# Attention with expert tiles inside it: staging, unit order and the first values of a block in a fused attention and mixture-of-experts kernel

## The chip, the cores and the metric

The kernel runs on one core of a Trainium2 chip. The metric is the device time of one execution in microseconds. The kernel before took 1174.25 us (median of 3 runs, 1170.03 to 1174.77).

## The reference

```python
x = x + attn(layernorm(x))            # x: [2, 2048, 128] fp32
x = x + ffn(layernorm(x))

def attn(x):                          # 16 heads of 8
    xn = layernorm(x) * gamma + beta
    q, k = l2_normalize(heads(xn @ w_q)), l2_normalize(heads(xn @ w_k))
    v = heads(x @ w_v)
    resonance = 0.5 + 0.5 * tanh((q @ k.T - 0.27) * 15.0)
    gate_q = 0.25 + 0.75 * sigmoid(q . g_q)         # gate_k alike
    return merge((resonance * gate_q * gate_k.T) @ v) @ w_o + b_o

def ffn(x):                           # 8 experts, 128 -> 512 -> 128, top 1
    p = softmax(x @ switch_w + switch_b)
    e = argmax(p)
    return (gelu(x @ w1[e] + b1[e]) @ w2[e] + b2[e]) * max(p)
```

## The kernel before

The 4096 tokens are eight chunks of 512, four for each of the two batches; a query chunk meets the four key chunks of its own batch. The 16 heads are four groups of four. A *tile* is the score matrix of one head, 128 keys by 512 queries; a chunk has 4 groups x 16 key blocks x 4 heads = 256 tiles. The resonance is a sigmoid, and one ScalarE call takes a *unit* of up to three tiles from three PSUM banks into the ring in SBUF. `unit_plan` cuts a chunk into 88 units, 80 of three tiles and 8 of two. Scores have two sets of three banks (`BUFS`), the ring has room for four units (`SLOTS_U`), one PSUM bank (`acc`) sums the values, and one (`misc`) serves all other matmuls in turn.

TensorE's program (`chunk`, L1331) goes through the units: it draws the scores of unit u+2, which waits until ScalarE has finished unit u; then the values of each *quad* (four heads of one key block) whose last tile lies in unit u; then a job, if one is planned for this unit. Its queue is in order, so a wait in a job holds the scores behind it. ScalarE (`units`, L595) waits for a unit's scores and for the values of the quads that hold the ring slots it overwrites. VectorE empties the accumulator after each group (`take_group`, L917) before the next group's first values may begin.

The *prologue* of a chunk is everything that makes its keys, values, queries and gates: layernorm, projections, square sums, inverse norms by Newton steps (`rsqrt`, L664), gates, a split of each number into two fp16 parts, transposes. The prologues of chunks 0 to 3 run ahead of the attention; those of chunks 4 to 7 run within chunks 0 to 3 as jobs at `PROLOGUE_AT`. Queries and query gates are stored to DRAM and loaded again by the sync engine's queue group by group (`load_q`, `load_gates`). The *post* jobs (`POST_AT`: output projection, transpose, logits, rank) of the chunk before run within each chunk, and GpSimd scatters the routed rows into `slot_rows`. Each engine runs the chunks of a batch as one hardware loop (`Fori`).

After the attention come the last chunk's post and the experts: 40 tiles of 128 routed rows in five rounds of eight. For each, the row is fetched and transposed (L1363), ScalarE copies the expert's weights into place (`stage_weights`, L621), TensorE does the up matmuls (L1371), VectorE adds b1 (L1074), ScalarE does the gelu (L643), TensorE the down matmuls (L1380), VectorE adds b2 and the residual (L1094, L1095), GpSimd scatters the tile to the output (L513). Up to 16 tiles are known to be full before the last chunk's routing (`FULL`), and a second schedule (`schedule`, L999) places the rest.

Of the kernel before, what the change touches and what calls it, by code (L numbers as in the profile page):

```python
# [5 lines left out]
ALU = mybir.AluOpType  # L6
# [4 lines left out]
I32 = mybir.dt.int32  # L11
# [16 lines left out]
RING = 16  # L28


J_X1T, J_QK0, J_QK1, J_GDOT, J_V, J_GATE, J_Q, J_K0, J_K1 = range(9)
PROLOGUE_JOBS = 9
J_WO, J_LNT, J_LOGITS, J_RANK = range(4)
POST_JOBS = 4


POST_AT = (3, 10, 12, 26)
PROLOGUE_AT = (34, 39, 40, 42, 43, 57, 58, 59, 60)
ROUTES_AT = 16
GATES_AT = 54  # L40
AHEAD = 2
ROWS_BUFS = 8
WORK_BUFS = 4


def unit_plan(tiles):

    n = -(-tiles // UNIT)
    n = -(-n // SLOTS_U) * SLOTS_U
    sizes = [tiles * (u + 1) // n - tiles * u // n for u in range(n)]  # L50
    at = [sum(sizes[:u]) for u in range(n)]
    return list(zip(at, sizes))


def build(nc, x, w_q, w_k, w_v, g_q, g_k, w_o, b_o, gamma, beta, switch_w, switch_b, w1, b1, w2, b2, out):
# [9 lines left out]
    NT = -(-(N // P + E - 1) // ROWS_BUFS) * ROWS_BUFS  # L65
    NS = NT + AHEAD
    CAP = N
    MC = CAP // P
    EARLY = QC
    RW = 2 * D + 2  # L70
    PROB, TOKEN = 2 * D, 2 * D + 1
    QS = 2 * HD
    OCT = H * QS // P
    EW = FC * D + FC + D
    REGION = CAP + P
# [3 lines left out]
    CONSTS = 17  # L79
    WEIGHT_LOADS = 10  # L80
    PROLOGUE_STEPS = 47
    SPLIT_STEPS = 2
    POST_STEPS = 32
    SCHEDULE_STEPS = 16
    LOOP_STEPS = (POST_STEPS + PROLOGUE_STEPS, POST_STEPS + SCHEDULE_STEPS)
    FULL = 2 * ROWS_BUFS

    assert FULL <= -(-(N - CH - E * (P - 1)) // P)
    NH = 2 * TPC * H
    LOOP_JOBS = (POST_JOBS + PROLOGUE_JOBS, POST_JOBS)  # L90
    plan = unit_plan(TILES)
    U = len(plan)
    GROUP_END = [sum(t0 < (g + 1) * KB * HG for t0, _ in plan) for g in range(G)]
    unit_of = {t: u for u, (t0, n) in enumerate(plan) for t in range(t0, t0 + n)}
    slot_of = {t: u % SLOTS_U * UNIT + t - t0 for u, (t0, n) in enumerate(plan) for t in range(t0, t0 + n)}
    assert SLOTS_U * UNIT <= RING and U % SLOTS_U == 0 and U % BUFS == 0
# [4 lines left out]
    with ExitStack() as ctx:  # L101
# [7 lines left out]
        q_dram = nc.dram_tensor("q_split", (NCH * H * QS, CH), F16, kind="Internal").ap()  # L109
        gate_dram = nc.dram_tensor("q_gates", (NCH * H, CH), F32, kind="Internal").ap()  # L110
# [15 lines left out]
        iota_t = sb("iota_t", [P, NS])  # L126
# [24 lines left out]
        xres = sb("xres", [P, (NCH + 1) * TPC * D])  # L151
# [10 lines left out]
        nt_a = sb("nt_a", [P, QC * 2 * TPC * H])  # L162
        nt_b = sb("nt_b", [P, QC * 2 * TPC * H])
        x1 = sb("x1", [P, TPC, D])
        x1t = sb("x1t", [P, CH])
        qk = sb("qk", [P, 2, TPC, D])
        qkn = sb("qkn", [P, 2, TPC, D])
        ss = sb("ss", [P, QC * 2 * TPC * H])
        inv = sb("inv", [P, QC * 2 * TPC * H])
        gsum = sb("gsum", [P, QC * 2 * TPC * H])  # L170
        gdot = sb("gdot", [P, QC * TPC, 2 * H])
        gates = sb("gates", [P, 2, TPC, H])
        qs = sb("qs", [P, TPC * H, 2, HD], F16)
        ks = sb("ks", [P, TPC * H, 4, HD], F16)
        qt = sb("qt", [P, OCT, CH], F16)
        gate_t = sb("gate_t", [H, CH])


        qm = sb("qm", [P, G, CH], F16)
        gt = sb("gt", [P, CH])  # L180
# [18 lines left out]
        live = sb("live", [P, 1])  # L199
# [8 lines left out]
        picked = sb("picked", [P, NS, E])  # L208
        done_s = sb("done_s", [P, NS])
        cum_e = sb("cum_e", [P, E])  # L210
        part_e = [sb(f"part_e{i}", [P, E]) for i in range(2)]
        started = sb("started", [P, NS, E])
        began = sb("began", [P, NS, E])
        tile_e = sb("tile_e", [P, NS])
        tile_s = sb("tile_s", [P, NS])
        first_slot = sb("first_slot", [P, NS], I32)
        eid = sb("eid", [P, NS], I32)


        ring_flat = ring[:].rearrange("p r n -> p (r n)")  # L220
        taken = [0]

        def after_ring(*shape):
            size = 1
            for n in shape:
                size *= n
            at = taken[0]
            taken[0] += size
            assert taken[0] <= RING * CH
            names = "abc"[:len(shape)]  # L230
            pattern = f"p ({' '.join(names)}) -> p {' '.join(names)}"
            return ring_flat[:, at:at + size].rearrange(pattern, **dict(zip(names, shape)))


        x1_early = ring_flat[:, 0:QC * CH].rearrange("p (t d) -> p t d", d=D)
        x1t_early = ring_flat[:, QC * CH:2 * QC * CH].rearrange("p (c n) -> p c n", c=QC)
        qk_early = ring_flat[:, 2 * QC * CH:4 * QC * CH]

        squares_early = kw[:, EARLY * G * CH:].bitcast(F32)


        fr = sb("fr", [P, ROWS_BUFS, RW])
        fw1 = after_ring(WORK_BUFS, F)
        stage = after_ring(WORK_BUFS, EW)
# [8 lines left out]
        ftt = after_ring(2, P)  # L253
        fh = after_ring(2, FC * P)
        fg = after_ring(2, FC * P)


        loaded_x = [sem(f"loaded_x{c}") for c in range(T // CH)]
        loaded_late = sem("loaded_late")
# [14 lines left out]
        proj_full = sem("projections_full")  # L274
        proj_free = sem("projections_free")
        value_full = sem("values_full")
        value_free = sem("values_free")
        turn_full = sem("turns_full")
        turn_free = sem("turns_free")
# [7 lines left out]
        q_stored = sem("q_stored")  # L287
        gate_stored = sem("gate_stored")
        q_loaded = [sem(f"q_loaded{g}") for g in range(G)]
        gt_loaded = sem("gt_loaded")  # L290
# [15 lines left out]
        staged = sem("staged")  # L306
        sp_turns = sem("sp_turns")
# [11 lines left out]
        def step_job(b, s):  # L319

            done = b * QC * LOOP_JOBS[0]
            return (s - b * QC) * LOOP_JOBS[b] + done

        LAST_POST = QC * (LOOP_JOBS[0] + LOOP_JOBS[1])


        T_Q, T_K0, T_K1, T_GATE = range(4)
        TURNS = 4
        TURN_BANK = (4, 0, 1, 5)

# [8 lines left out]
        def _(sp):  # L339
            for c in range(NCH):  # L340
                src = x_tok[c * CH:(c + 1) * CH, :].rearrange("(t p) d -> p t d", p=P)
                dst = xres[:, (c + 1) * CH:(c + 2) * CH].rearrange("p (t d) -> p t d", t=TPC)
                sp.dma_start(dst, src).then_inc(loaded_x[c] if c < EARLY else loaded_late, 16)

            def store_gates(c, evacuated, at):
                sp.wait_ge(evacuated, at)
                sp.dma_start(gate_dram[bass.ds(c * H, H), :], gate_t[:]).then_inc(gate_stored, 16)

            def store_queries(c, evacuated, at):
                sp.wait_ge(evacuated, at)  # L350
# [1077 lines left out]
```

## Time and profile before

| | |
|---|---|
| median of 3 runs | 1174.25 us |
| the profiled execution: time, span | 1171.71 us, 1169.9 us |
| ScalarE busy | 1029.2 us, 88% |
| TensorE busy (matmuls) | 957.3 us, 82% |
| VectorE busy | 366.8 us, 31% |
| GpSimd busy | 78.3 us, 7% |
| mean granted TensorE clock | 0.962 of full speed |

The span runs from the first to the last instruction in the trace; the execution's own time has 1.8 us more. A share of busy time is a mean over stages with different limits, so the stages are read one by one.

### The profile page before, as it was taken

The numbers are of one execution on the slowest core, as the hardware profiler recorded it, in microseconds if no ns is written. First come the engines' busy times: TensorE is split into PE (matmuls) and PEld (weight loads), VectorE is DVE, ScalarE is ACT, GpSimd is POOL, SyncE is SP. The second block draws the span as 40 slices with busy tenths as digits, with TensorE's granted clock in tenths as the row PEclk, the third lists the DMA queues.
The fourth block names the chain that finished last, engine by engine and source line by source line (L and its number), as shares of the span: only waits on it lengthen the run. The fifth ranks groups of instructions, "written<-read, shape, count | busy, mean of one in ns | idle before, by whom it ended". The sixth has DMA issues, their size and how long they took to land. (4 is left out here: it accounts for less than half of the span.)

```text
span 1169.9 us, 22836 instructions
## 1 busy us (share of the span) xinstructions
PE 957.3 (82%) x7500; PEld 313.4 (27%) x7500; DVE 366.8 (31%) x1309; ACT 1029.2 (88%) x883; POOL 78.3 (7%) x103
## 2 busy tenths in 40 slices
PE   4478887898788888888988888888888888856896
PEld 3432221222122212121211121111211121126795
DVE  6953510354033503350320023002300230037574
ACT  1279898989989899989999989998999999955685
POOL 1000000010001000100010001000000000003343
PEclk9789999999989999999999999998999999988898
DMA  3023000000000000000200000000000001002321
GB/s 84 13 75 77 6 16 13 7 23 6 15 11 24 5 16 15 24 5 16 87 23 6 6 17 23 6 5 17 10 19 5 20 5 51 1 1 57 104 82 40
DMA packets 39988, 30.30 MB, mean 26 GB/s; under 512 B 13625, under 2 KB 36158, under 8 KB 39888
## 3 DMA queue, kind: packets, MB, share of 16 engines
q1 hardware_dynamic: 35632, 22.31, 7.3%
q0 software_dynamic: 2816, 6.33, 1.6%
q8 instruction: 67, 1.10, 0.4%
q10 hardware_dynamic: 1440, 0.28, 0.1%
q14 instruction: 33, 0.27, 0.1%
HBM read 19.02 MB, written 10.40 MB: 25 GB/s over the span
## 5 line engine op out<-in xcount | busy, mean ns | idle before, releaser
L605 ACT ACTIVATE ring<-psum 128x1536 f32<-128x1536 f32 (+1 forms) x704 | 926.1, 1558 | 38.9 <-PE psum L1278 35.3
L1291 PE MATMUL psum<-ring,vw 128*32 128x512 f32 x4096 | 555.7, 611 | 1.9 <-issue 1.7
L1278 PE MATMUL psum<-qm,kw 32*128 32x512 f16 x2048 | 276.4, 388 | 135.4 <-ACT ring L605 120.2
L1278 PEld LDWEIGHTS psum<-qm,kw 32*128 32x128 f16 x2048 | 68.0, 91 | 594.6 <-ACT ring L605 542.7
L923 DVE SCALAR_TENSOR_TENSOR ft<-psum,own_rows,ft 128x512 f32<-128x512 f32 x24 | 18.0, 750 | 420.2 <-PE psum L1291 420.2
L1291 PEld LDWEIGHTS psum<-ring,vw 128*32 128x32 f32 x4096 | 81.2, 108 | 124.4 <-issue 121.1
L520 POOL COPY rows<-tok_i 128x4 int32 (+1 forms) x8 | 2.7, 342 | 920.4 <-DVE slot_i L992 920.4
L1371 PE MATMUL psum<-ring 128*128 128x128 f32 x328 | 50.9, 302 | 9.6 <-DVE ring L1082 8.7
L513 POOL DMA_INDIRECT out_dram<-fo,fr x40 | 39.5, 987 | 148.9 <-DVE fo L1095 148.3
L1371 PEld LDWEIGHTS psum<-ring 128*128 128x128 f32 x328 | 43.3, 206 | 16.5 <-DVE ring L1082 15.1
L643 ACT ACTIVATE ring<-ring 128x512 f32<-128x512 f32 x40 | 25.2, 630 | 24.1 <-DVE ring L1074 23.4
L1380 PE MATMUL psum<-ring 128*128 128x128 f32 x320 | 44.5, 285 | 0.0
L1380 PEld LDWEIGHTS psum<-ring 128*128 128x128 f32 x320 | 41.2, 202 | 0.0
L625 ACT ACTIVATE ring<-kw 128x512 f32 x42 | 26.5, 630 | 9.5 <-issue 7.4
L1074 DVE TENSOR_TENSOR ring<-psum,ring 128x512 f32<-128x512 f32 x41 | 28.4, 692 | 20.5 <-PE psum L1371 20.1
L524 POOL DMA_INDIRECT slot_rows<-rows,slot_i x32 | 31.7, 991 | 14.1 <-issue 7.0
L626 ACT ACTIVATE ring<-experts 128x644 f32 x42 | 30.4, 724 | 0.0
L921 DVE TENSOR_SCALAR ft<-psum,own_rows 128x512 f32<-128x512 f32 x8 | 6.0, 751 | 59.2 <-PE psum L1291 59.2
L941 DVE TENSOR_TENSOR rows<-rows,psum 128x512 f32<-128x512 f32 x9 | 6.2, 689 | 54.3 <-PE psum L1304 54.3
L1163 PE MATMUL psum<-ident,qs 128*128 128x128 f16 x64 | 5.3, 230 | 20.4 <-DVE qs L778 18.1
L979 DVE COPY rank<-psum 128x64 f32<-128x64 f32 x9 | 2.0, 224 | 48.8 <-PE psum L1327 48.8
L1363 PE MATMUL psum<-ident,fr 128*128 128x128 f32 x42 | 12.3, 292 | 5.0 <-DMA fr<-slot_rows 5.0
(190 smaller groups left out, 545.4 us busy)
## 6 DMA issues: line engine op xcount, KB each, us to landing
fr<-slot_rows SPq DMA_DIRECT2D x42, 129.0 KB, 2.1
qm<-q_split SPq DMA_DIRECT2D x256, 16.0 KB, 1.7
xres<-in_L_attn_x_dram SPq DMA_DIRECT2D x8, 256.0 KB, 6.3
q_split<-qt SPq DMA_DIRECT2D x8, 256.0 KB, 2.2
gt<-q_gates SPq DMA_DIRECT2D x128, 16.0 KB
experts<-in_L_ffn_w_dram SPq DMA_DIRECT2D x8, 256.0 KB, 3.2
kw<-in_L_ffn_w_dram SPq DMA_DIRECT2D x8, 256.0 KB, 4.3
slot_rows<-pad_rows SPq DMA_DIRECT2D x9, 129.0 KB
```

Of the source, the lines that this page charges most:

```text
L513: pool.indirect_dma_start(out_tok[:, :], bass.IndirectOffsetOnAxis(ap=fr[:, r, TOKEN:RW].bitcast(I32), axis=0), fo[:, r % WORK_BUFS, :], None,
L524: pool.indirect_dma_start(slot_rows[:, :], bass.IndirectOffsetOnAxis(ap=slot_i[:, t:t + 1], axis=0), rows[:, t, :], None).then_inc(rows_st ...
L605: act.activation(ring[:, r0:r0 + n, :], psum[:, b0:b0 + n, :], ACT.Sigmoid, scale=SHARP / SPLIT ** 2, bias=-SHARP * THRESHOLD).then_inc(si ...
L625: act.activation(fw1[:, r, :], w1_all[:, bass.ds(e * F, F)], ACT.Copy)
L626: act.activation(stage[:, r, :], experts[:, bass.ds(e * EW, EW)], ACT.Copy).then_inc(staged, 1)
L643: act.activation(fg[:, r % 2, :], fh[:, r % 2, :], ACT.Gelu_apprx_tanh).then_inc(gelu_ready, 1)
L923: dve.scalar_tensor_tensor(ft[:], acc, own_rows[:, g:g + 1], ft[:], ALU.mult, ALU.add).then_inc(acc_free, 1)
L1074: dve.tensor_tensor(fh[:, r % 2, :].rearrange("p (c n) -> p c n", c=FC), psum[:, 2 + r % 2, :].rearrange("p (c n) -> p c n", c=FC), fb1[:, ...
L1278: last = pe.matmul(psum[:, u % BUFS * UNIT + i, :], kw[rows_j, at:at + P], qm[rows_j, g, :], start=True, stop=True, tile_position=(QR * j, 0))
L1291: last = pe.matmul(acc[QR * j:QR * (j + 1), :], vw[:, at:at + QR], ring[:, slot_of[tile], :], start=(kb == 0), stop=(kb == KB - 1), tile_p ...
L1371: last = pe.matmul(psum[:, 2 + r % 2, f * P:(f + 1) * P], fw1[:, r % WORK_BUFS, f * P:(f + 1) * P], ftt[:, r % 2, :], start=True, stop=True)
L1380: last = pe.matmul(psum[:, 4 + r % 2, 0:D], fg[:, r % 2, f * P:(f + 1) * P], fw2[:, r % WORK_BUFS, f, :], start=(f == 0), stop=(f == FC - 1))
```

## The change

- The hardware loops are gone; all programs are written out. The order of tiles comes from one list over all chunks (`tile_order`): 2048 tiles in units of three, without regard to chunks. Chunk 0 takes its key chunks one after another for all groups, so it has 16 *blocks* of 16 tiles; chunk 4 has 8 blocks, the others 4.
- Only chunk 0 is prepared ahead of the attention. The prologues of chunks 1 to 3 run within chunk 0 (`FIRST_AT`), those of chunks 4 to 7 within chunks 1 to 4 (`LATER_AT`). Queries and gates stay in SBUF, in five slots.
- Jobs of chunks 1 and later stand at units that are multiples of four (`quad_at`).
- 16 expert tiles run within chunks 5 to 7 (`EXPERT_AT`): a job "turn" (down matmuls of tile x-2, transpose of tile x) and a job "up" four units later. Their gelu is a sigmoid on ScalarE and arithmetic on VectorE; their weights, and those of the next four tiles, are copied into place by GpSimd. 23 tiles are left for the end, 39 in all. Full tiles are scheduled in two steps, 13 and then up to 21, and the pads are five tiles long for each expert.
- The first values of each block but the first are issued in the unit after the one in which their last tile lies (`last_unit`).

The diff, cut to its core:

```diff
-POST_AT = (3, 10, 12, 26)
-PROLOGUE_AT = (34, 39, 40, 42, 43, 57, 58, 59, 60)
-ROUTES_AT = 16
-GATES_AT = 54
+POST_AT = {"wo": 0, "lnt": 2, "logits": 3, "rank": 5}
+FIRST_AT = ({"x1t": 1, "qk0": 3, "qk1": 4, "gdot": 8, "k0": 17, "k1": 18, "v": 19, "gt": 22, "q0": 23, "q1": 24},
+            {"x1t": 20, "qk0": 25, "qk1": 28, "gdot": 32, "k0": 38, "k1": 39, "v": 40, "gt": 44, "q0": 45, "q1": 46},
+            {"x1t": 42, "qk0": 48, "qk1": 49, "gdot": 52, "k0": 59, "k1": 60, "v": 62, "gt": 64, "q0": 66, "q1": 68})
+LATER_AT = {"x1t": 4, "qk0": 6, "qk1": 7, "gdot": 8, "k0": 11, "k1": 12, "v": 13, "gt": 14, "q0": 15, "q1": 16}
+EXPERT_AT = ((5, (9, 11, 13, 15, 17, 19)), (6, (6, 8, 12, 14, 17)), (7, (6, 10, 12, 14, 16)))
+SIGMOID_AFTER = 9
+EARLY_TILES = 13
...
+    def quad_at(s, i):
+        return 4 * (-(-(s * CHUNK_TILES + 8) // (4 * UNIT)) + i)
...
+    for tile, u in enumerate(expert_units):
+        at_unit["turn", tile] = u
+        at_unit["up", tile] = u + 4
...
-            for c in range(max(EARLY, G)):
-                if c < EARLY:
-                    store_queries(c, turn_free, turns_before(c, T_Q) + 1)
-                    store_gates(c, turn_free, turns_before(c, T_GATE) + 1)
...
+            def stage_early(x):
+                if x >= WORK_BUFS:
+                    pool.wait_ge(fo_ready, x + 1)
+                r = x % WORK_BUFS
+                e = pool.value_load(eid[0:1, x:x + 1], min_val=0, max_val=E - 1)
+                pool.tensor_copy(fw1[:, r, :], w1_all[:, bass.ds(e * F, F)])
+                pool.tensor_copy(stage[:, r, :], experts[:, bass.ds(e * EW, EW)]).then_inc(staged, 1)
...
+                    if x > 0:
+                        result(x - 1)
+                    stage_early(x + 2)
...
+                if u >= SLOTS_U:
+
+                    act.wait_ge(pv_done, (t0 - (SLOTS_U - 1) * UNIT - 1) // HG + 1)
...
+            def loop_activation(x):
+
+                act.wait_ge(loop_hidden, x + 1)
+                act.activation(fg[:, x % 2, :], fg[:, x % 2, :], ACT.Sigmoid,
+                               scale=GELU_SLOPE * GELU_CUBIC).then_inc(loop_sigmoid, 1)
...
+            take_block(blocks[1])
+            norms(1)
+            take_block(blocks[2])
+            finish_keys(1)
...
+            def expert_job(kind, x):
+                if kind == "turn":
+                    free(kind, x)
+                    if x > 1:
+                        pe.wait_ge(loop_gelu, x - 1)
+                        for f in range(FC):
+                            last = pe.matmul(misc[:, P:P + D], fg[:, x % 2, f * P:(f + 1) * P],
+                                             fw2[:, (x - 2) % WORK_BUFS, f, :], start=(f == 0), stop=(f == FC - 1))
...
+                elif kind == "up":
+                    pe.wait_ge(staged, x + 1)
...
+            def last_unit(q):
+
+                unit = (q * HG + HG - 1) // UNIT
+                return min(unit + 1, UNITS - 1) if q in block_of and q > 0 else unit
...
+            for u in range(UNITS):
+                if u + BUFS < UNITS:
+                    scores(u + BUFS)
+                while done < GROUPS and last_unit(done) <= u:
+                    values(done)
+                    done += 1
+                while at_unit[upcoming] <= u:
```

## Rows read from the trace of the kernel before

**Rows 1.** The page: the span, and the busy time of every engine.

```profile
span 1169.9 us, 22836 instructions
...
PE 957.3 (82%) x7500; PEld 313.4 (27%) x7500; DVE 366.8 (31%) x1309; ACT 1029.2 (88%) x883; POOL 78.3 (7%) x103
```

**Rows 2.** Busy time by stage: before the attention, chunks 1 and 5.

```profile
core 0: us, PE busy (x) PEld busy (x) DVE busy (x) ACT busy (x) POOL busy (x), PEclk, DMA share, GB/s
0.00:71.40 71.40, 33.42 (x231) 28.50 (x231) 57.82 (x165) 22.43 (x32) 4.35 (x23) 0.83 0.21 56
...
193.40:318.10 124.70, 107.82 (x856) 27.67 (x848) 39.03 (x141) 116.43 (x93) 4.24 (x5) 0.97 0.05 14
...
679.40:799.00 119.60, 100.30 (x796) 21.53 (x791) 18.96 (x84) 115.42 (x91) 4.34 (x5) 0.99 0.05 12
```

**Rows 3.** ScalarE's timeline in chunk 1: start, us, line, operation, idle before.

```profile
219.16 0.24 ACT L613 ACTIVATE sig_pos<-lg 128x32 f32<-128x32 f32 x1
...
219.39 34.18 ACT L605 ACTIVATE ring<-psum 128x1536 f32<-128x1536 f32 x26
```

**Rows 4.** Timeline, chunks 1 and 2: scores (L1278), values (L1291), sigmoids.

```profile
220.91 0.39 PE L1278 MATMUL psum<-qm,kw 32*128 32x512 f16 x3 [0.19 <-ACT ring L605]
...
221.23 1.06 PE L1291 MATMUL psum<-ring,vw 128*32 128x512 f32 x8
...
222.25 0.39 PE L1278 MATMUL psum<-qm,kw 32*128 32x512 f16 x3
...
226.67 1.06 PE L1291 MATMUL psum<-ring,vw 128*32 128x512 f32 x8
...
227.66 0.39 PE L1278 MATMUL psum<-qm,kw 32*128 32x512 f16 x3
...
377.99 0.39 PE L1278 MATMUL psum<-qm,kw 32*128 32x512 f16 x3
...
378.51 1.45 ACT L605 ACTIVATE ring<-psum 128x1536 f32<-128x1536 f32 x1 [0.27 <-PE psum L1278]
```

**Rows 5.** Waits of ScalarE: us, times, longest; 193 to 318 us, 193 to 215, 250 to 290.

```profile
ACT ring L605 <- PE psum L1278: 8.3, 11, 2.0
...
ACT ring L605 <- PE psum L1278: 4.1, 4, 2.0
...
ACT ring L605 <- PE psum L1278: 3.9, 6, 1.3
```

**Rows 6.** VectorE's timeline before the attention: normalising, the last gate fold.

```profile
13.00 4.19 DVE L694 TENSOR_SCALAR ring<-xres,mv,rs 128x128 f32<-128x128 f32 x16
...
23.22 0.42 DVE L820 TENSOR_REDUCE gate_beta<-qkn 128x32 f32<-128x256 f32 x1
```

**Rows 7.** VectorE in chunk 1's prologue: first and last of 21 rows.

```profile
262.65 1.22 DVE L744 TENSOR_REDUCE ss<-qkn 128x128 f32<-128x1024 f32 x1
...
271.88 0.30 DVE L780 COPY ks<-ks 128x512 f16<-128x512 f16 x1
```

**Rows 8.** Timeline after the attention: routing, the last schedule, up matmuls, last output.

```profile
1038.03 0.75 DVE L923 SCALAR_TENSOR_TENSOR ft<-psum,own_rows,ft 128x512 f32<-128x512 f32 x1 [27.63 <-PE psum L1291]
...
1054.23 0.68 DVE L1074 TENSOR_TENSOR ring<-psum,ring 128x512 f32<-128x512 f32 x1
...
1072.05 0.16 DVE L1111 SCALAR_TENSOR_TENSOR pad_f<-iota_e,run 128x8 f32<-128x8 f32 x1
...
1077.96 0.17 DVE L1113 CAST pad_slot<-pad_f 128x8 int32<-128x8 f32 x1
...
1127.38 1.16 PE L1371 MATMUL psum<-ring 128*128 128x128 f32 x8
...
1129.52 1.16 PE L1371 MATMUL psum<-ring 128*128 128x128 f32 x8
...
1160.21 0.35 DVE L1095 SCALAR_TENSOR_TENSOR fo<-fo,fr 128x128 f32<-128x128 f32 x1
```

**Rows 9.** GpSimd, grouped by line: count, busy us, mean ns.

```profile
L497 POOL MEMSET xres<- 128x512 f32 x1 | 0.5, 514 | 0.0
```

More of the change, by code:

```diff
@@ L1115, in _ @@
[L1115 to L1120 removed]
+            routes()
+            take_block(blocks[0])
+            ranks()
+            schedule_full(0, EARLY_TILES)
+            loop_turn(0)
+            take_block(blocks[1])
@@ new lines, in values @@
+            def values(q):
+                s, g, kb, _ = tiles[q * HG]
+                c = s // QC * QC + kb // TPC
+                pe.wait_ge(sig_done, (q * HG + HG - 1) // UNIT + 1)
+                if q in block_of and block_of[q] > 0:
+                    pe.wait_ge(acc_free, block_of[q])
+                if g == 0 and s % QC == 0 and kb % TPC == 0 and c > 0:
+                    pe.wait_ge(misc_free, misc_no["v", c] + 1)
+                for j in range(HG):
+                    at = (c * TPC + kb % TPC) * D + j * QR
+                    last = pe.matmul(acc[QR * j:QR * (j + 1), :], vw[:, at:at + QR],
+                                     ring[:, slot_of[q * HG + j], :],
+                                     start=(q in block_of), stop=(q + 1 in ends), tile_position=(0, QR * j))
+                last.then_inc(pv_done, 1)
@@ new lines, in _ @@
+            pe.wait_ge(lead_taken, TAKEN_K1)
+            pe.wait_ge(lead_q, 1)
+            scores(0)
+            pe.wait_ge(lead_q, 2)
+            scores(1)
+            pe.wait_ge(lead_taken, TAKEN_GT)
+            def last_unit(q):
+                unit = (q * HG + HG - 1) // UNIT
+                return min(unit + 1, UNITS - 1) if q in block_of and q > 0 else unit
+            done = 0
+            jobs = iter(misc_order)
+            upcoming = next(jobs)
+            for u in range(UNITS):
+                if u + BUFS < UNITS:
[4 more added lines that the diff above has]
+                while at_unit[upcoming] <= u:
+                    if upcoming[0] in ("turn", "up"):
+                        expert_job(*upcoming)
+                    else:
+                        job(*upcoming)
+                    upcoming = next(jobs)
@@ new lines, in _ @@
+            turn_rows(IN_LOOP)
+            turn_rows(IN_LOOP + 1)
+            for kind in ("wo", "lnt", "logits"):
+                job(kind, NCH - 1)
+            up(IN_LOOP)
+            up(IN_LOOP + 1)
+            job("rank", NCH - 1)
+            turn_rows(IN_LOOP + 2)
+            down(IN_LOOP)
+            for x in range(IN_LOOP + 1, FULL - 2):
+                up(x + 1)
+                turn_rows(x + 2)
+                down(x)
+            up(FULL - 1)
+            down(FULL - 2)
+            down(FULL - 1)
```

1538 lines of the change are left out of this document (808 added, 730 removed).

## The prediction

> **What bounds the kernel now.** I read the page first, for the engines' shares and the number of sigmoid calls; then the busy time by stage; then ScalarE's timeline and waits in one chunk; then TensorE's timeline in an undisturbed stretch; last, VectorE ahead of the first unit and at the end. The page gives ScalarE 88% of the span and TensorE 82% [rows 1]: two engines near their limit, so a share alone decides nothing. The stages do [rows 2]. Up to 71.4 us VectorE is busy for 57.8 us and no score is drawn. From 71.4 to 1038.0 the eight chunks of attention run. After 1038.0 come the last chunk's routing and 40 expert tiles, and the kernel ends at 1169.9. So it is 71.4 + 966.6 + 131.9 us, and the change touches all three.
>
> *The attention.* One unit is a sigmoid over three score tiles. Scores that TensorE may only draw when ScalarE has finished a unit follow each other at 1.34 us (220.91 to 222.25), and this is a unit's price on ScalarE; a call that starts on an empty ScalarE lasts 1.45 us [rows 4]. A unit needs three score matmuls (0.32 us to the next work, 220.91 to 221.23) and, in three units of four, one set of values (0.99 us, 226.67 to 227.66) [rows 4]. Four units cost TensorE 4 x 0.32 + 3 x 0.99 = 4.25 us and ScalarE 5.36 us. ScalarE is the bound, by 1.1 us in four units, and all that slack lies in the one unit of four that has no values. 88 units a chunk (80 of three tiles, 8 of two) at that pace are 80 x 1.34 + 8 x 0.91 = 114.5 us (0.91 takes one tile's 512 elements, 0.43 us, off 1.34); the chunks take 116.4 to 124.7 (two of the eight stand in [rows 2]). The rest is waits of ScalarE for scores [rows 5]: in chunk 1, 8.3 us, 4.1 of them in the first 22 us (the loop's start, the queries' reload) and 3.9 while one prologue's matmuls pass through TensorE.
>
> *The end.* A tile takes 2.14 us from one set of up matmuls to the next (1127.38 to 1129.52), and TensorE is busy for nearly all of it: the 8 up matmuls 1.0 to 1.16, the transpose and the 8 down matmuls the rest [rows 8].
>
> **The change part by part.** The profiled execution of before took 1171.7 us, 1.8 more than its span, and lies 2.5 under the median of the three runs; I make the sum against 1171.7.
>
> *Lead-in.* The kernel starts attention when chunk 0 alone is prepared. The statistics still cover four chunks, until 13.0 us [rows 6]. Then, on VectorE: one chunk normalised, a quarter of 4.19, 1.1. What follows in before, weights, folds and the second rsqrt, runs without a break from 17.19 to 23.64, 6.45 us; about 1.1 of it is moved ahead or behind: 5.4. So 19.5, and two half projections and gate products (five calls, 2 us) later, 21.5, the squares are summed. From there one prologue's chain of sums, norms, scaling and splits is in chunk 1, L744 to L780, 262.65 to 272.18 = 9.5 us [rows 7]; keys split first, so they are done near 30 and the queries, with one copy more, near 31.7. 16 transposes, taken at 2 us (twice what 8 matmuls of values take [rows 4]), and two evacuations of some 0.7 put the keys at 33.4, ScalarE's query copies at 34 and 35. First unit: 35 us, against 71.4. Bounds: 32 to 40 (the transposes hidden; everything behind them twice as long). No trip of the queries through DRAM is left.
>
> *Units.* 2048 tiles in threes are 683 units, 682 steps x 1.34 = 913.9, and from the last start to the end of the last values 2.9, as before: the call 1.45 and values 1.06 [rows 4], 0.4 between.
>
> *Extra calls on ScalarE.* A pair of route sigmoids over 32 elements pushes the next unit off by 0.24 (219.16 to 219.39) [rows 3]: 0.12 a call. 16 expert sigmoids over 512 elements, 0.12 and 480/1536 of 1.34, 0.54 each = 8.6; 7 pairs of routes 1.7; 7 gate sigmoids over 128, 0.20 each, 1.4. All on the bound: 11.7.
>
> *First values of a block, one unit later.* There are 16 + 8 + 6 x 4 = 48 blocks, 47 with a block before. The accumulator must be emptied by VectorE (0.75 us) before a block's first values; at their natural unit they would wait for it, one unit later not, if VectorE is free. But the ring holds four units. The sigmoid of unit u overwrites unit u-4, whose last quad must have gone through the values. With h the unit in which the first quad ends, that quad began in h-1, so unit h+3 waits for it, and its values are now issued behind the scores of h+3. Those scores start 1.52 us after unit h+1 starts (220.91 after 219.39) [rows 3, 4]; plus 0.32, plus values 1.06, plus 0.13 from a matmul's end to ScalarE (378.38 to 378.51) [rows 4] is 3.03, against two steps, 2.68: 0.35 us of stall a head. 47 x 0.35 = 16. Bounds: 0 (they overlap with other waits) and 0.5 each, 23 (if 0.15 more goes from engine to engine).
>
> *Matmul jobs between units.* Chunk 0 now hides three prologues instead of one, in places that mostly aren't the free unit. A prologue cost ScalarE 3.9 us of waits, and each of its 6 breaks another 0.11 of refilling (1.45 - 1.34), 4.6 [rows 4, 5]: 3 x 4.6 = 13.8. TensorE agrees that this is tight: 85.3 units need 85.3 x 0.32 + 64 x 0.99 = 90.7 and 30 jobs of 0.5 to 1.1 us some 22 more, 113 against ScalarE's 114. In chunks 1 to 4 each job (40, and 28 of routing in seven chunks) stands in the unit without values: 0.32 + 1.1 = 1.4, nearly inside 1.34. Here I take 1 us a chunk, 4; bounds 0 and 4.6 each. Expert work, up 1.0 and down with a transpose 1.1, fits the same unit; 34 jobs, 3 us; bounds 0 and 34 x 0.35 = 12. The reload at a chunk's start and the hardware loop go: nothing left.
>
> *Weights staged on GpSimd.* TensorE's up job waits for it with scores queued behind. Staging of tile x+2 can begin when tile x-1 is scattered and is due 12 units = 16 us after the turn of x+1, of which scores, down and transpose, VectorE's three small calls and the scatter use some 4.3: 11.8 us are free. The nearest row is a 512-element memset, 0.51 us [rows 9]; 1156 elements are 1.2 us by it, and nearly ten times that fits. Cost 0, as the cover is that gap; without it the excess would come once a tile. Should VectorE stand still during these copies, it would lose 16 x 1.2 = 19 us of time that is mostly idle, 0 again. The Trainium skill (GPSIMD Engine Reference, 1. Specifications, and 3.1 Elementwise) speaks against this move: GpSimd shares its SBUF interfaces with VectorE, with contention when VectorE reads two SBUF inputs, and its simple loops run at 1.03 to 1.8 cycles an element. By that page, an estimate, 1156 elements are 1.0 to 1.7 us, and the sum would be the same.
>
> *The end.* 23 tiles instead of 40. After the last values, routing up to the first tile's add took 16.2 us (1038.03 to 1054.23), and the last schedule takes 6.1 (1072.05 to 1078.1) [rows 8]; with route and rank between, some 2.5 each, and two adds, I count 28 us until tile 17, 4 tiles in 9, a restart of the pipeline behind the last loads of 5, 17 x 2.14 = 36.4, and 9.7 from the last output row's arithmetic to the end (1160.21 to 1169.9) [rows 1, 8]: 88 against 131.9. Bounds 80 and 97 (the 6 us gap that loads behind the pads cost before comes back).
>
> *Sum.* 35.0 + 913.9 + 2.9 + 11.7 + 16.0 + 13.8 + 7.0 + 88.0 = 1088.3, plus 1.8 = **1090 us**. The attention stays as long as it was (965.3 against 966.6) with three prologues and 16 tiles inside; 36 us are won ahead and 44 behind.
>
> **The rivals.**
> - *Heads and jobs cost nothing*, since their delays fall on each other: 1090 - 16 - 20.8 = 1053. For it: only 0.3 of chunk 1's 8.3 us of waits fell outside the loop's start and the prologue [rows 5]. Against: chunk 0 has no slack at all. Chance 0.12.
> - *Every job costs as in before*, 4.6 us for 9 jobs = 0.51 each, wherever it stands: 132 jobs = 67 instead of 20.8, 1136 us. For it: TensorE's queue is in order, a job that waits for VectorE holds the scores. Against: the free unit. Chance 0.14.
> - *Slower: VectorE late at the block ends.* It empties the accumulator in program order, behind chains such as the 9.5 us one, while a block of chunk 0 lasts 16 tiles = 7.1 us; TensorE then waits at the head with all scores behind it. One late head costs its lateness; 47 heads late by (1171.7 - 1090)/47 = 1.7 us bring it level, more is slower. For it: in chunk 0 the chain of norms stands between two block ends. Against: VectorE is busy for 39 of 124.7 us with one prologue, 19 with none [rows 2], so some 20 for each: 3 prologues and 12 us of blocks are 75 to 90 of 128; after chunk 0 the blocks are four times as long. Chance 0.07, 0.05 of it past the bound and 0.02 level.
> - *The forecast*: 0.67, its own range 1070 to 1112 (heads 0 to 23, sparse jobs 0 to 30, lead-in and end as bounded, not all at one end).
>
> **The numbers.** Range 1053 to 1130: it takes in the cheap rival and the lower part of the dear one, leaving 2 in 10. The three runs spread over 0.4%, so 0.5% is about what can be told from no change. Faster by over 0.5%: 0.67 + 0.12 + 0.14 = 0.93; within 0.02; slower 0.05.
>
> **What would show it.** First sigmoid over scores near 35 us; the last near 998; ScalarE waits of about 0.35 us for values, 47 times, at block heads; waits for scores of 14 us in chunk 0 and few later; expert sigmoids 0.54 each; GpSimd copies of 1 to 3 us and no wait of TensorE for them; 23 tiles at 2.14 us behind. I am wrong if TensorE's in-order waits for VectorE or GpSimd repeat in every chunk (later last sigmoid), or if the end is bound by loads rather than by TensorE.

## The result, and the profile after

The changed kernel takes 1094.59 us (median of 4 runs, 1092.02 to 1096.09), the kernel before 1174.51 us beside it: a ratio of 0.932, 95% interval 0.928 to 0.936. The profiled execution took 1094.16 us, 1.8 more than its span of 1092.4.

The page of the changed kernel, the lines that answer to [rows 1], and the largest group (count | busy us, mean ns | idle before):

```profile
span 1092.4 us, 19071 instructions
...
PE 939.9 (86%) x7513; PEld 312.3 (29%) x7513; DVE 425.0 (39%) x1363; ACT 980.6 (90%) x793; POOL 101.6 (9%) x139
...
L564 ACT ACTIVATE ring<-psum 128x1536 f32<-128x1536 f32 (+1 forms) x683 | 929.8, 1542 | 29.7 <-PE psum L1461 19.0
```

Its busy time by stage (columns as in [rows 2]): ahead of the attention, chunk 0, chunk 1, chunk 5, and behind the last values.

```profile
0.00:38.30 38.30, 12.89 (x69) 10.39 (x69) 26.82 (x101) 5.47 (x8) 3.39 (x20) 0.87 0.53 131
38.30:175.10 136.80, 117.75 (x947) 37.99 (x951) 69.97 (x162) 118.12 (x89) 0.00 (x0) 0.96 0.01 2
175.10:293.27 118.17, 105.87 (x866) 27.69 (x858) 39.95 (x145) 116.35 (x90) 4.24 (x5) 0.99 0.02 6
...
646.59:765.52 118.93, 108.02 (x873) 30.84 (x869) 36.19 (x116) 117.17 (x94) 15.31 (x21) 0.99 0.07 19
1004.80:1092.40 87.60, 61.04 (x413) 55.84 (x413) 53.92 (x172) 40.04 (x65) 29.85 (x33) 0.80 0.16 47
```

The attention takes 966.5 us, as in before (966.6), though three prologues and 16 expert tiles have moved into it. The gain lies outside: 33.1 us ahead (38.3 against 71.4) and 44.3 behind (87.6 against 131.9), where 17 tiles fewer at 2.14 us make 36.4, an estimate from [rows 8]. No run takes back the unrolled loops, the order of tiles or the places of the jobs one by one; that the attention kept its length is what all of them do together.

ScalarE's waits in the changed kernel, first in chunk 0, then from chunk 1 to the last unit (us, times, longest); they answer to [rows 5]:

```profile
ACT ring L564 <- PE psum L1445: 9.5, 15, 1.3
ACT ring L564 <- PE psum L1461: 9.1, 15, 1.7
...
ACT ring L564 <- PE psum L1461: 10.1, 30, 1.3
ACT ring L564 <- PE psum L1445: 1.1, 3, 0.7
```

L1445 draws scores and L1461 values. Behind chunk 0 ScalarE hardly ever waits for scores. What is left are waits for values, and those stand at block heads. One head in the timeline of chunk 1:

```profile
202.35 6.98 ACT L564 ACTIVATE ring<-psum 128x1536 f32<-128x1536 f32 x5
206.70 0.39 PE L1445 MATMUL psum<-qm,kw 32*128 32x512 f16 x3
206.88 0.75 DVE L868 TENSOR_SCALAR ft<-psum,own_rows 128x512 f32<-128x512 f32 x1 [4.76 <-PE psum L1461]
208.04 0.39 PE L1445 MATMUL psum<-qm,kw 32*128 32x512 f16 x3 [0.95 <-ACT ring L564]
208.37 1.07 PE L1461 MATMUL psum<-ring,vw 128*32 128x512 f32 x8
209.56 4.13 ACT L564 ACTIVATE ring<-psum 128x1536 f32<-128x1536 f32 x3 [0.23 <-PE psum L1461]
```

Nothing follows the scores of 206.70: the head's values are put off. VectorE empties the accumulator by 207.63 and TensorE stands idle for 0.95 us, until ScalarE frees the next three banks. Then come those scores, the late values, and the sigmoid that waited for them. Ends are the measure here. Calls that start on a busy ScalarE are entered in the trace ever earlier (the sigmoid of 202.35 is recorded with 1.61 us, that of 209.56 with 1.45), so starts are blurred. The call before ends at 209.33, the waiting one at 209.56 + 1.45 = 211.01: a step of 1.68 us, against a median step of 1.344 us over all 682. This head costs 0.33 us.

### The profile page after: what moved, and what is told of

Read it like the earlier page. It is cut to its first block, busy times and chain, and to the rows that moved or that the text cites. A ratio compares the mean times of both kernels' runs of the same rounds, so it can differ in the third digit from the quotient of the medians.

```text
span 1092.4 us, 19071 instructions
## 1 busy us (share of the span) xinstructions
PE 939.9 (86%) x7513; PEld 312.3 (29%) x7513; DVE 425.0 (39%) x1363; ACT 980.6 (90%) x793; POOL 101.6 (9%) x139
## 4 chain that ended last, share of the span: by engine, by line
ACT 40%; issue 32%; PE 20%; DVE 5%; DMA 1%; ACTq 0%; POOL 0%; SPq 0%; DVEq 0%; POOLq 0%
ACT ring L564 38%; PE psum L1461 9%; PE psum L1445 3%; PE psum L1508 2%; PE psum L1517 2%; ACT work L576 1%; PE psum L1282 1%; DMA xres<-in_L_attn_x_dram 1%; PE psum L1320 0%; DVE st L639 0%; DVE nt_a L632 0%; DVE nt_b L633 0%; PE psum L1310 0%; DVE work L681 0%; DVE work L707 0%
## 5 line engine op out<-in xcount | busy, mean ns | idle before, releaser
L1461 PE MATMUL psum<-ring,vw 128*32 128x512 f32 x4096 | 546.9, 613 | 1.0 <-issue 1.0
L1445 PE MATMUL psum<-qm,kw 32*128 32x512 f16 x2048 | 268.6, 387 | 93.0 <-ACT ring L564 91.5
L1445 PEld LDWEIGHTS psum<-qm,kw 32*128 32x128 f16 x2048 | 66.5, 91 | 534.3 <-ACT ring L564 508.4
L1461 PEld LDWEIGHTS psum<-ring,vw 128*32 128x32 f32 x4096 | 85.1, 109 | 134.6 <-issue 130.9
L870 DVE SCALAR_TENSOR_TENSOR ft<-psum,own_rows,ft 128x512 f32<-128x512 f32 x40 | 30.0, 750 | 183.4 <-PE psum L1461 183.4
L457 POOL DMA_INDIRECT out_dram<-fo,fr x39 | 38.3, 983 | 288.5 <-DVE fo L1012 288.2
L1019 DVE TENSOR_TENSOR work<-psum,work 128x512 f32<-128x512 f32 x16 | 11.1, 692 | 58.6 <-PE psum L1419 58.6
L1508 PE MATMUL psum<-work 128*128 128x128 f32 x184 | 29.5, 312 | 4.8 <-DVE work L1225 4.6
L607 ACT ACTIVATE work<-work 128x512 f32<-128x512 f32 x23 | 14.5, 629 | 21.0 <-DVE work L1217 20.9
L1517 PE MATMUL psum<-work 128*128 128x128 f32 x184 | 26.8, 293 | 1.5 <-ACT work L607 1.5
L1508 PEld LDWEIGHTS psum<-work 128*128 128x128 f32 x184 | 25.4, 215 | 8.3 <-DVE work L1225 7.8
L681 DVE SCALAR_TENSOR_TENSOR work<-psum,rs_again,qk_beta 128x256 f32<-128x256 f32 x32 | 13.9, 480 | 30.7 <-PE psum L1282 30.7
L750 DVE COPY kw<-psum 128x1024 f16<-128x1024 f16 x16 | 11.0, 691 | 37.8 <-PE psum L1320 37.6
L1517 PEld LDWEIGHTS psum<-work 128*128 128x128 f32 x184 | 24.8, 209 | 2.2 <-ACT work L607 2.2
L1282 PE MATMUL psum<-wqk_g,work 128*128 128x256 f32 x64 | 19.6, 436 | 2.0 <-DVE work L681 1.3
L1217 DVE TENSOR_TENSOR work<-psum,work 128x512 f32<-128x512 f32 x23 | 15.9, 693 | 12.1 <-PE psum L1508 11.9
L754 DVE COPY qm<-psum 128x1024 f16<-128x1024 f16 x14 | 9.7, 692 | 26.3 <-PE psum L1310 26.2
L1320 PE MATMUL psum<-ident,work 128*128 128x128 f16 x128 | 10.6, 232 | 10.8 <-DVE work L719 10.8
```

Of the source, the lines that this page charges most:

```text
L457: pool.indirect_dma_start(out_tok[:, :], bass.IndirectOffsetOnAxis(ap=fr[:, r, TOKEN:RW].bitcast(I32), axis=0), fo[:, r % WORK_BUFS, :], None,
L607: act.activation(fg[:, x % 2, :], fh[:, x % 2, :], ACT.Gelu_apprx_tanh).then_inc(gelu_ready, 1)
L681: last = dve.scalar_tensor_tensor(qk[:, :, tile, :], bank[:, t * 2 * D:(t + 1) * 2 * D].rearrange("p (a d) -> p a d", a=2), rs_again[:, lo ...
L870: dve.scalar_tensor_tensor(ft[:], acc, own_rows[:, g:g + 1], ft[:], ALU.mult, ALU.add).then_inc(acc_free, 1)
L1217: dve.tensor_tensor(fh[:, x % 2, :].rearrange("p (c n) -> p c n", c=FC), psum[:, 2 + x % 2, :].rearrange("p (c n) -> p c n", c=FC), fb1[:, ...
L1282: last = pe.matmul(bank[:, t * 2 * D:(t + 1) * 2 * D], turned_x[:, tile * P:(tile + 1) * P], wqk_g[:].rearrange("p a d -> p (a d)"), start ...
```

## The experiments

All medians are of 4 to 6 runs, the ratio is to the kernel before, timed beside it. The changed kernel's own ratio is 0.932 (0.928 to 0.936).

**The head's values without the delay.**

```diff
-                return min(unit + 1, UNITS - 1) if q in block_of and q > 0 else unit
+                return unit
```

Expected: 

> One line undone: the first values of a block are issued in the unit in which their last tile lies, ring of four units as in the changed kernel (1094.6 us). Theory A (the delay moves the wait from the accumulator to the ring, and the ring's wait sits on ScalarE, the bound): the 0.65 us that the step into the fourth unit behind a head takes too long, 47 times 0.65 = 30 us, go. In their place TensorE waits for VectorE's emptying, 0.75 us and a handover, less the 1.66 us between sets of values at full pace: about 0.5 us at the two heads in three whose quad ends one unit after the block before. That lies in TensorE's slack of 1.1 us in four units in chunks 1 to 7 and costs there nothing, in chunk 0 (15 heads) up to 0.5 us each. Sum: 1065 to 1080 us, and no wait of ScalarE for values. Rival B (the accumulator's wait holds the scores behind it and costs as much as it saves): within 5 us of 1094.6. Rival C (the delay is worth its while): slower, up to 47 times 0.5 = 24 us, 1118 us.

Measured: 1086.37 us, ratio 0.927 (0.924 to 0.930). Chunk 0 and chunk 1 by the windows, then TensorE's waits in chunk 0, then in chunks 1 to 7:

```profile
37.48:180.40 142.92, 121.76 (x951) 37.47 (x951) 69.92 (x162) 117.96 (x89) 0.00 (x0) 0.94 0.01 2
180.40:296.15 115.75, 104.37 (x862) 27.28 (x858) 39.94 (x145) 115.75 (x91) 4.25 (x5) 1.00 0.02 6
...
PE psum L1461 <- DVE ft L870: 8.9, 9, 2.0
...
PE psum L1461 <- DVE ft L870: 11.4, 16, 1.3
PE psum L1461 <- DVE ft L868: 3.4, 5, 0.7
```

The wait has changed places, as theory A says: ScalarE waits for values no more, and TensorE waits for VectorE. But what it costs depends on the place. In chunk 0 (9 waits, up to 2.0 us each) the chunk is 6.1 us longer in this profile, that of the slowest of the five runs, 142.9 against 136.8. In chunks 1 to 7, 14.8 us of such waits lie in TensorE's slack and chunk 1 gains 2.4 us. So the delay pays in chunk 0 and costs elsewhere, and my size for the gain (15 to 30 us) was too large for both reasons: a head costs 0.33, not the 0.65 I had read from starts, and chunk 0 loses.

**A ring of five units**, with the delay. The weights of the projections, their product with gamma, and beta's projection moved into the work area to make room.

```diff
-SLOTS_U = 4
+SLOTS_U = 5
```

Expected: 

> The ring has room for five units instead of four, the delay of the heads is kept; three small tensors of the projections (weights, folded weights, beta) lie in the work area to make room, which no theory gives a time. Theory A (ScalarE's stall at a head is the ring's wait for values issued one unit late): with one unit more of room the stall goes whole, as 1.34 us more are allowed and 0.65 was late. 47 heads: 1094.6 - 30 = 1065 us, down to 1060 if other steps profit. Rival B (the stall is TensorE's own time: two sets of values and three scores in one step are 2.3 us, whatever the ring allows, and ScalarE then waits for scores instead): under 5 us won, and the waits for values appear again as waits for scores in the same steps.

Measured: 1088.26 us (1081.33 to 1091.85), ratio 0.929 (0.926 to 0.932); that interval overlaps with the changed kernel's, so the median settles nothing. The trace, that of the fastest of the six runs, does for the mechanism: all 47 head steps together are 1.9 us over the median step, against 24.4 in the changed kernel. In chunks 1 to 7 ScalarE waited for the changed kernel's values 10.1 us; here it waits 2.7 us and for scores alone. Yet the attention (first to last sigmoid) shortened by only 12.3 us, from 963.5 to 951.2: the other steps took some 10 us more, 6.8 of them in chunk 0, where the time turned from waits for values into waits for scores (16.0 us instead of 9.5). Both theories hold in part: A outside chunk 0, B in it.

**A ring of five without the delay** (both edits).

Expected: 

> Ring of five units and no delay of the heads, the same placing of the three small tensors. Theory A: neither wait is left on ScalarE, and it comes within 5 us of the better of the two kernels with one edit each, 1060 to 1075 us. Rival (the accumulator's wait on TensorE costs when the ring no longer does): slower than the ring of five with the delay by 0.5 us a head in chunk 0 alone, 7 us, or in all chunks, 24 us.

Measured: 1086.03 us, ratio 0.928 (0.925 to 0.931), level with each of the two alone, so my 1060 to 1075 was missed. Chunk 0 is at 141.7 us, in place of the 133.9 of the ring of five with the delay: more ring does not help where TensorE waits for the accumulator.

**The delay in chunk 0 only**, beside the changed kernel once more.

```diff
-                return min(unit + 1, UNITS - 1) if q in block_of and q > 0 else unit
+                return unit + 1 if q in block_of and 0 < q < CHUNK_TILES // HG else unit
```

Expected, the changed kernel again: 

> The changed kernel itself once more, on the chip and in the hour of the next three, as their standard. No theory is told apart by it: 1090 to 1098 us.

Expected, the edit: 

> Ring of four units; the first values of a block are delayed by a unit only for the heads within chunk 0 (15 of the 47), all others stand at their natural unit. Theory A (the delay has two faces: in chunk 0, where blocks last 7 us and VectorE is behind with the prologues, it hides 8.9 us of TensorE's waits for the accumulator; elsewhere it only makes ScalarE wait for the ring): chunk 0 as in the changed kernel, 136.8 us, and not 142.9; chunks 1 to 7 as with no delay anywhere. 1086.4 - 6.1 = 1080 us, and 14 below the changed kernel. Rival (chunk 0's 142.9 without the delay was its own low TensorE clock, granted 0.94, and not the heads): chunk 0 comes out anywhere between 137 and 143, and the kernel within 3 us of 1086.

Measured: the changed kernel 1094.93 us, ratio 0.933 (0.930 to 0.936); the edit 1083.06 us, ratio 0.922 (0.920 to 0.925). The windows of chunks 0 and 1 with the edit:

```profile
38.70:175.69 136.99, 117.64 (x947) 37.93 (x948) 69.85 (x162) 118.09 (x89) 0.00 (x0) 0.96 0.01 1
175.69:291.35 115.66, 104.99 (x866) 27.37 (x863) 39.94 (x145) 115.66 (x89) 4.24 (x5) 1.00 0.02 6
```

Chunk 0 is back at 137.0 and chunk 1 keeps 115.7. The intervals lie apart, so that the edit is faster than the changed kernel by 11.9 us is shown; I had expected 14. What the delay is worth in chunk 0 these medians don't show alone: 1083.1 is only 3.3 us under the 1086.4 without any delay, their intervals just touch, and 1083.1 lies at the edge of what the rival allowed too. The windows and the next experiment do. With the delay and a ring of four, chunk 0 takes 136.8, 136.9 and 137.0 us in three profiles, without it 142.9, and 141.7 with a ring of five.

**The same with a ring of five, and with the statistics of each chunk taken as its rows land.**

```diff
-            def statistics(src, lo, hi):
+            def statistics(src, lo, hi, loads=None):
                 for t in range(lo, hi):
+                    if loads and t % TPC == 0:
+                        dve.wait_ge(loads[t // TPC], 16)
...
-            for c in range(QC):
-                dve.wait_ge(loaded_x[c], 16)
-            statistics(tokens(0, QC), 0, QC * TPC)
+            statistics(tokens(0, QC), 0, QC * TPC, loaded_x)
```

Expected, the statistics alone on the changed kernel: 

> The statistics of each of the first four chunks start when its own rows have landed, instead of all 16 calls behind the fourth load (landed at 9.50 us in the changed kernel; the 16 calls took 3.19 us from there). Theory A (the lead-in is a chain on VectorE that begins with the last load): twelve of the sixteen calls lie ahead of the last load, 12 x 0.2 = 2.4 us; first sigmoid near 35.9 instead of 38.30, 1092.2 us. Rival (queues' landings or TensorE's part bound the first unit): first sigmoid within 0.5 us of 38.3, 1094.6.

Expected, ring of five and delay in chunk 0: 

> The same with a ring of five units. Theory A (what a unit of room more does in chunk 0 adds to it): chunk 0 at 133.9 us as in the ring of five with all heads delayed, the rest as in the ring of five without delay, 1086.0 - 7.8 = 1078 us. Rival (a deeper ring brings nothing once the delay is gone outside chunk 0): equal to the ring of four with the same delay, within 2 us.

Expected, all three: 

> Ring of five, delay in chunk 0 only, and the statistics of each chunk as its rows land. Theory A: 2 us less than the one before, as the first sigmoid came 1.9 us sooner by that edit alone: 1076 us, 18 below the changed kernel. Rival (the 2 us are lost again in chunk 0, where VectorE and TensorE set the time): 1078 us.

Measured: the statistics alone 1092.66 us, ratio 0.934 (0.931 to 0.937), no difference that the runs can tell. Its first sigmoid stands at 36.41 us, and at 36.73 with all three edits; the eleven profiles without this edit have it between 37.16 and 39.25, 38.2 on average, so some 1.6 us is the edit's, and the spread from run to run is as large. With the ring: 1080.03 us, 0.920 (0.917 to 0.923). All three: 1078.81 us, 0.918 (0.916 to 0.921), the fastest here, 16.1 us below the changed kernel. The steps from 1083.1 to 1080.0 and to 1078.8 have overlapping intervals and are not shown one by one, nor is which of their theories and rivals holds. In the ring of five chunk 0 did not come out at 133.9 as I expected, but at 136.9: its 133.9 before was that profile's. One step is shown. The ring of five without any delay took 1086.0 us (0.925 to 0.931), with the delay in chunk 0 alone 1080.0 (0.917 to 0.923), and these two differ by nothing else: the delay saves 6.0 us there. Both profiles have a granted clock of 0.95 in chunk 0 and take 141.7 and 136.9 us, so that it is the heads and not the clock.

**GpSimd copies each tile's weights four times, and ten times.**

```diff
+                for again in range(4):
-                pool.tensor_copy(fw1[:, r, :], w1_all[:, bass.ds(e * F, F)])
-                pool.tensor_copy(stage[:, r, :], experts[:, bass.ds(e * EW, EW)]).then_inc(staged, 1)
+                    pool.tensor_copy(fw1[:, r, :], w1_all[:, bass.ds(e * F, F)]).then_inc(copied, 1)
+                    last = pool.tensor_copy(stage[:, r, :], experts[:, bass.ds(e * EW, EW)])
...
```

Expected, four: 

> GpSimd copies each tile's weights four times (one after another, with a wait between), so a tile's staging takes 4 x 1.39 = 5.6 us and a little, instead of 1.39, 20 tiles. Theory A (the staging has 11.8 us to spare before TensorE's up job): no change, 1094.6 us within 3. Rival B (GpSimd's copies slow VectorE's work by sharing its way to SBUF, and TensorE waits for that): 16 tiles x 4.2 us more of copies in chunks 5 to 7; VectorE's busy time there rises, and the kernel by up to some 10 us.

Expected, ten: 

> Ten copies for each tile, 14 us and some waits between them, against a cover of 11.8 us. Theory A: past the cover each tile in the loop is late by 14 + about 1 - 11.8 = 3 us, and TensorE waits at the up job with the scores behind it, less the 1.3 to 2.7 us of scores already drawn: 16 x 1 to 3 = 16 to 48 us, most where the turns are close together (chunk 5, every 8 units = 10.7 us, where GpSimd cannot even keep the pace of 14 us a tile), 1110 to 1145 us. Rival (the cover is much larger than I counted): no change.

Measured: four 1097.96 us, ratio 0.937 (0.933 to 0.941); ten 1150.73 us, ratio 0.982 (0.978 to 0.986). With ten, chunks 5 to 7 take 134.4, 132.6 and 134.4 us, 14 to 16.5 more each, and TensorE waits for the copies (chunks 5 to 7; us, times, longest):

```profile
PE psum L1425 <- POOL work L483: 32.9, 11, 5.8
```

The cover exists and ends between four and ten copies; the eleven waits are 3.0 us each. The 46.1 us that chunks 5 to 7 grew by lie within my 16 to 48, but above the 32.9 of waits: TensorE is also busy for 19.5 us more, at a granted clock of 0.92, 0.95 and 0.92 instead of 0.99 to 1.00. The kernel's 1150.7 lies outside my 1110 to 1145 for another reason: the end, from the last sigmoid's start, takes 101.9 us instead of 90.5, which I had not counted. Four copies show the same in small. The attention is unchanged, each chunk within 0.3 us, last sigmoid at 1002.16 against 1001.85; but the end takes 93.8 us, 3.3 more, where the eleven profiles with one copy have 89.7 to 90.6. The medians (0.933 to 0.941 against 0.930 to 0.936) don't tell the two kernels apart. In the end the copies of the last staged tiles run beside the last chunk's routing, a chain on VectorE. The same instruction, first with four copies, then in the changed kernel:

```profile
1013.20 0.64 DVE L656 TENSOR_SCALAR var_eps<-var 128x4 f32<-128x4 f32 x1
```

```profile
1011.41 0.17 DVE L650 TENSOR_SCALAR var_eps<-var 128x4 f32<-128x4 f32 x1
```

An instruction over four elements lasts 0.64 us instead of 0.17, about as long as a copy (0.61). Of the 13 such instructions that run beside the copies, nine last 0.41 to 0.64 us and four 0.15 to 0.17, and from the first of the chain to the next normalising pass 6.7 us (1010.84 to 1017.57) instead of 3.2. VectorE is held by the copies again and again, though not by each of them, and these 3.5 us account for the end's 3.3.

**Every prologue job within the attention issues its matmuls twice.**

```diff
+                    for _ in range(twice):
+                        make_gdot(misc, x1t)
                     make_gdot(misc, x1t).then_inc(misc_full, 1)
```

(and so for the six other kinds.) Expected: 

> Each of the 70 prologue jobs inside the attention (30 in chunk 0, 40 in chunks 1 to 4) issues its matmuls or transposes twice, into the same bank; routing and expert jobs once. The 30 jobs of chunk 0 have 25.6 us of matmuls by the profile. Theory A (chunk 0 has no slack on TensorE, chunks 1 to 4 have 1.1 us in each unit where the jobs stand, of which a job takes about 0.8): chunk 0 grows by most of 25 us, to about 160 from 136.8; chunks 1 to 4 by at most 0.5 us a job, 5 us each or less. Sum 1125 to 1140 us. Rival B (chunk 0's excess is waits of TensorE for VectorE, which doubled matmuls would partly fill): chunk 0 grows by under 10 us.

Measured: 1115.78 us, ratio 0.952 (0.948 to 0.956), 21 us more than the changed kernel; chunk 0:

```profile
39.25:190.21 150.96, 133.12 (x1139) 55.69 (x1140) 69.74 (x162) 118.60 (x89) 0.00 (x0) 0.99 0.01 1
```

Chunk 0 grew by 14.2 us, by nearly as much as TensorE's busy time in it (15.4), while VectorE's did not move. Chunks 1 to 4, with 40 jobs doubled, grew by 1.1, 0.7, 3.4 and 2.4 us, 0.19 a job; chunk 0 by 0.47 a job. That is nearer to theory A than to its rival (under 10 us), but short of its 25 us, and the kernel is under its 1125: TensorE's time in chunk 0 goes onto the kernel's almost whole, and a job in the unit without values is nearly free. I had counted 25 us of added work at its busy time; TensorE's busy time grew by 15.4 only, with a granted clock of 0.99 instead of 0.96.

**Expert sigmoids over 32 of 512 elements.** The rest of the sigmoid, and so the gelu of 16 tiles, is left out.

```diff
-                act.activation(fg[:, x % 2, :], fg[:, x % 2, :], ACT.Sigmoid,
+                act.activation(fg[:, x % 2, 0:32], fg[:, x % 2, 0:32], ACT.Sigmoid,
```

Expected: 

> The expert sigmoids in chunks 5 to 7 cover 32 of their 512 elements a partition; for the other 480 the sigmoid is left out, so the gelu of 16 tiles is not computed. Theory A (their 0.54 us are all on the bound): 0.42 us each less, 16 x 0.42 = 6.7 us, 1087.9. Rival (in chunks 5 to 7 ScalarE waits for TensorE's expert jobs anyway, and a shorter call only lengthens the wait): under 2 us.

Measured: 1089.37 us, ratio 0.929 (0.925 to 0.934), 5.2 to 5.6 below the changed kernel, with intervals that overlap. In the trace 15 of the 16 steps over an expert sigmoid shrink from 1.85 to 1.45 us, 0.40 each; one, at a block head, is 2.25, and all 16 together are 5.6 us shorter. Their price is on the bound, as taken.

## Where the prediction was right, and where not

The forecast was 1090 us and the measurement 1094.6. The terms, measured from the ends of the 683 sigmoids of the profile:

| term | predicted | measured |
|---|---|---|
| lead-in, to the first sigmoid | 35.0 | 38.3 |
| 682 units | 913.9 | 916.6 (1.344 each) |
| extra calls | 11.7 | 11.0 (16 x 0.51, 7 x 0.21, 7 x 0.19) |
| 47 heads | 16.0 | 24.4 |
| jobs of chunk 0 | 13.8 | 11.2 |
| other jobs | 7.0 | 0, within 1 |
| from the last sigmoid to the end | 90.9 | 90.6 |
| span | 1088.3 | 1092.4 |

The seven measured terms make 1092.1. The steps outside chunk 0 without a head or an extra call are 0.8 us over the median together, and two heads have an extra call in them, so that 0.7 is counted twice; the rest is rounding. That the total is only 4 us off is in part luck: the heads were 8.4 us too low, and all jobs together 9.6 too high.

*Lead-in.* Off by 3.3 us, one wait that I read over. Two rows of the changed kernel say why; they answer to [rows 6]:

```profile
9.50 3.19 DVE L639 BATCH_NORM_STATS2 st<-xres 128x6 f32<-128x128 f32 x16 [1.69 <-DMA xres<-in_L_attn_x_dram]
...
16.15 1.11 DVE L655 TENSOR_SCALAR work<-xres,mv,rs 128x128 f32<-128x128 f32 x4
```

I took the statistics to end at 13.0 us as in before. There each chunk's calls ran as its load landed; in the new program all 16 stand behind the wait for all loads, so they begin at 9.50 and normalising begins at 16.15, 3.15 late. From there on the chain went as worked out (22.15 us to the first sigmoid, 22 predicted). The experiment with the statistics moved it back by some 1.6.

*Heads.* The mechanism is right, and so is its price: the median head costs 0.33 us, 0.35 predicted. What was mis-sized is that I gave every head the clean price. In chunk 0, where jobs and heads meet, 15 heads cost 10.7 us (5.2 at 0.35 each); that the jobs make the difference no run shows by itself. Outside it, 32 heads cost 13.7 (11.2 at 0.35 each): three cost 1.42 us each, where TensorE's clock fell (below). With the delay kept and the ring at five, the head term is 1.9 us, which shows it to be the ring's wait.

*What I did not ask* is what the heads would cost without the delay. That it moved a wait from the accumulator to the ring I had seen; that the accumulator's wait would lie in TensorE's slack for the 32 heads outside chunk 0, and cost 3.4 us over all of them, I had not. The delay costs the changed kernel 11.9 us against a delay in chunk 0 alone.

*Jobs.* Chunk 0's is near its term, and the doubled jobs show that TensorE's time is on the bound there, though it is busy for 117.8 of 136.8 us. Those in the unit without values cost nothing that can be measured, at the low end of my bounds; the rival that every job costs 0.51 us wherever it stands falls to the same run (0.19 each when doubled). The rival that heads and jobs cost nothing falls to the head steps.

*VectorE late at block ends*, the slower rival, did not come true in the changed kernel, where no values wait for VectorE. Without the delay it is real in chunk 0: TensorE waits 8.9 us in 9 heads, 1.0 us each, below the rival's break-even of 1.7; in chunks 1 to 7 it waits 0.7 us at each of 21 heads, inside its slack.

*Staging.* The two copies of a tile take 0.653 + 0.732 = 1.39 us against 1.2 estimated, no matmul waits for them, and the cover was about as large as counted: ten copies, some 14 us, came 3.0 us late where they came late. That no staging costs anything was wrong in one place. The last two tiles are staged while VectorE starts the last chunk's routing. GpSimd's last copies, then VectorE's residual add (L884) and its product with the gates (L875), over their 8 calls (min/median/max ns, first and last start):

```profile
1005.42 0.73 POOL L481 COPY work<-experts 128x644 f32 x1
1006.08 1.12 POOL L480 COPY work<-kw 128x512 f32 x1
1007.15 0.71 POOL L481 COPY work<-experts 128x644 f32 x1
...
L884 DVE TENSOR_TENSOR rows<-xres,bo x8: 684/686/1757, 179.5 to 1006.7; 128x512 f32<-128x512 f32 x8
L875 DVE TENSOR_TENSOR ft<-ft,gt x8: 691/692/1646, 178.9 to 1005.1; 128x512 f32<-128x512 f32 x8
```

Both take their longest here, 1.07 and 0.95 us over their medians. The output projection starts right behind the product (1006.83), so its 0.95 us lies on the path that sets the end; the add's does not, as VectorE's next step still waits 0.56 us for that projection. It is some 1 us, hidden in an end term that came out right.

The Trainium skill (SBUF — State Buffer, Who interferes with whom) says that a VectorE instruction with two SBUF inputs and a GpSimd one that reads SBUF exclude each other, and that the loser stands still until the other is done. The trace agrees with both halves: the product ended 0.59 us behind the copy of 1005.42 and the add 0.55 us behind that of 1007.15, where either takes 0.69 alone, so they did nearly all their work when those copies were through, and the copy of 1006.08, beside the product, took 1.12 us instead of 0.63. For the copy's own time the Trainium skill's GPSIMD Engine Reference (3.1 Elementwise) gave an estimate of 1.0 to 1.7 us; 1.39 lies in it.

*The end.* The whole is right, 87.6 us against 88, but not each part: the tiles behind the loop start at 1018.59, 14.4 us behind the last values and between the steps of the routing, where I had 28 us ahead of the first, and TensorE then waits 4.6 us for VectorE. Once the pipeline runs, a tile follows the other at the same step as in [rows 8], 2.14 us:

```profile
1018.59 3.76 PE L1508 MATMUL psum<-work 128*128 128x128 f32 x16
...
1048.56 1.16 PE L1508 MATMUL psum<-work 128*128 128x128 f32 x8
1050.70 1.16 PE L1508 MATMUL psum<-work 128*128 128x128 f32 x8
```

## What to carry to other kernels

Where a wait is put off to spare one engine, ask at each place which engine has slack there: the same delay of one unit saved 6 us where TensorE had little slack and cost 12 where it had 1.1 us in four units to spare. Price a stall from ends of calls, not from starts, when calls queue up. Work that is free beside one stage isn't free beside the next: staging on GpSimd cost nothing during the attention, and held up the short VectorE chain behind it.

## What the runs showed of the hardware

*The clock can fall in the gap that the delay makes.* Stretches of the changed kernel around a head of chunk 5 (columns as in [rows 2]), and TensorE's scores and values in it:

```profile
677.20:679.20 2.00, 0.44 (x6) 0.10 (x3) 0.59 (x1) 2.00 (x3) 0.00 (x0) 0.99 0.00 0
679.20:682.60 3.40, 3.06 (x15) 0.70 (x19) 0.00 (x0) 2.08 (x3) 0.00 (x0) 0.50 0.00 0
682.60:684.60 2.00, 2.00 (x22) 0.35 (x14) 0.00 (x0) 2.00 (x2) 0.00 (x0) 1.00 0.00 0
...
679.54 0.61 PE L1445 MATMUL psum<-qm,kw 32*128 32x512 f16 x3 [0.95 <-ACT ring L564]
680.08 3.14 PE L1461 MATMUL psum<-ring,vw 128*32 128x512 f32 x16
```

TensorE works for 0.44 us of 2.0 at the full clock of 2.4 GHz, as the delayed values leave two steps with scores alone. Then the granted clock falls to 0.50, the level of 1.2 GHz, just as the late values and the next ones are due: 16 matmuls last 3.14 us, where 8 at the full clock last 1.06. ScalarE waits through it, and this head costs 1.42 us instead of 0.33. Outside chunk 0 the clock falls at four of the 32 heads: at this one, at two more of 1.42 us, and at one where the step costs 0.64 us, 0.19 of it a gate sigmoid, and the next one 0.84. A second profile of the changed kernel has the falls at the same four heads; other kernels here have some or all of theirs at other heads. The delay is not needed for a fall: without it the clock fell twice outside chunk 0, with steps 1.44 and 1.08 us over the median.

How much of the spread of 0.4% between runs of one kernel comes from such falls was not tried. In the six runs with a ring of five and the delay, time and mean granted clock go together (1081.3 us at 0.979, 1091.9 us at 0.961); in the four with the small sigmoids they don't (1091.3 us at 0.975, 1088.3 us at 0.972).

*VectorE can be held by GpSimd's copies even over four elements*, 0.64 us against 0.17, by the run with four copies.
